# Router logits as sixteen further columns of V's and the output projection's products, with a new order of the steps per batch

### Which function is being tuned?

```python
q, k, v = (x @ q_w.T + q_b), (x @ k_w.T + k_b), (x @ v_w.T + v_b)   # split into 16 heads of 16
q, k = rope(q), rope(k)
attn = softmax(q k^T / 4) v                                # per head
x1 = layernorm(x + attn @ out_w.T + out_b)
logits = x1 @ gate_w.T                                     # 16 experts
w, idx = top_k(sigmoid(logits) normalised, 2)              # two experts, weights divided by their sum
out = layernorm(x1 + sum over the two experts of w * down(silu(gate(x1)) * up(x1)))
```

### Which lines change?

The logits are no longer computed from x1. The gate's weights, each column less its mean and with the sign turned, become 16 further columns of V's weights (so x's part of the logits falls out of V's product, 272 columns wide), and the output projection's weights times them become 16 further columns of the output projection (the attention's part). Their sum, with a bias, is kept in y_gate; the exponential takes it with the layer norm's 1/deviation as its scale. The units xt and lg and the copy x1T go; V's and the output's products are each split into two units (vv0, vv1, op0, op1), since 2 x 272 columns do not fit a bank. GpSimd gets one more small addition per batch, VectorE three more additions, ScalarE three more copies or exponentials less the copy of x1T. The wider weights are made once, in iteration 2, from two further loads. The order of the units and of ScalarE's and VectorE's work per step is new; the place in the lists and the running sums have a lag of 5 iterations in place of 6, normalising to x1 has 5 in place of 4.

```diff
-    (0, "pv3", 4), (0, "xt", 5), (0, "mt1", 3),
-    (1, "tr0", 4), (1, "tr1", 4), (1, "lg", 5), (1, "ps", 6),
-    (2, "at", 4), (2, "pv0", 3),
-    (3, "qk0", 0),
-    (4, "op", 4), (4, "pv1", 3),
-    (5, "mt0", 2), (5, "qk1", 0),
-    (6, "vv", 2),
-    (7, "pv2", 3),
+    (0, "vv1", 3), (0, "pv3", 4),
+    (1, "mt1", 3), (1, "tr0", 4),
+    (2, "tr1", 4), (2, "qk0", 0),
+    (3, "at", 4),
+    (4, "pv0", 3), (4, "op0", 4),
+    (5, "op1", 4), (5, "mt0", 2),
+    (6, "pv1", 3), (6, "ps", 5), (6, "qk1", 0),
+    (7, "vv0", 2), (7, "pv2", 3),
 ]
 NAMES = [u[1] for u in UNITS]
 LAG = {u[1]: u[2] for u in UNITS}
 BANK = {name: n % 2 for n, name in enumerate(NAMES)}
+TAKEN_IN = {name: 2 if name[:2] in ("vv", "op") else 1 for name in NAMES}
...
-        N_W_DMA = 5
+            engine.wait_ge(emptied[name], TAKEN_IN[name] * (b + 1))
+        N_W_DMA = 7
...
+            for dst, src in ((wv[:, :, 0:D], wvT.rearrange("(c p) n -> p c n", p=P)),
+                             (gw[:], gateT.rearrange("(c p) n -> p c n", p=P)),
+                             (wo_turned, wo_rows.rearrange("(c p) n -> p c n", p=P)),
+                             (wo[:, :, 0:D], woT.rearrange("(c p) n -> p c n", p=P)),
+                             (bv_cols, bv.rearrange("(c p) n -> p c n", p=P)),
+                             (bo_cols, bo_rows.rearrange("(c p) n -> p c n", p=P)), (bo_sb[:], bo)):
...
+                was_emptied(pool, b, "vv0")
+                was_emptied(pool, b, "vv1")
+                pool.tensor_tensor(xb_gate[:], x_gate[:, b % 3], bo_gate[:].unsqueeze(1).to_broadcast([P, ST, E]),
+                                   ALU.add).then_inc(s_xgb, 1)
...
-                if runs(i, 6):
-                    running_sums(i - 6)
...
+                if runs(i, 5):
+                    running_sums(i - 5)
...
-            def v_out(b):
+            def v_out(b, t):
+                name = f"vv{t}"
                 if b >= 2:
                     act.wait_ge(filled["pv3"], b - 1)
                 elif b == 0:
                     act.wait_ge(s_setup_pool, 3)
-                empty(b, "vv", V[:, b % 2, :, :, 0:DH], unit("vv").rearrange("p (t h d) -> p t h d", t=ST, h=H))
+                empty(b, name, V[:, b % 2, t, :, 0:DH], unit(name)[:, 0:D].rearrange("p (h d) -> p h d", h=H))
+                if b >= 3:
+                    act.wait_ge(s_xgb, b - 2)
+                empty(b, name, x_gate[:, b % 3, t], unit(name)[:, D:D + E])
...
-                is_filled(act, b, "lg")
+                was_emptied(act, b, "op0")
+                was_emptied(act, b, "op1")
+                act.wait_ge(s_shift, b + 1)
                 if b >= 1:
                     act.wait_ge(s_route, ROUTE_STEPS * (b - 1) + 1)
-                nc.scalar.activation(sig[:], unit("lg")[:, 0:ST * E].rearrange("p (t e) -> p t e", t=ST),
-                                     ACT.Exp, scale=-1.0).then_inc(emptied["lg"], 1)
+                for t in range(ST):
+                    nc.scalar.activation(sig[:, t], y_gate[:, t], ACT.Exp, scale=rstd[:, t:t + 1]).then_inc(s_sig, 1)
...
+                    if step == 4 and runs(i, 3):
+                        pv_out(i - 3, 0)
+                    elif step == 6:
+                        if runs(i, 2):
+                            maxima_rows(i - 2, 0)
+                        if runs(i, 3):
+                            pv_out(i - 3, 1)
                     if runs(i, 3):
                         exp(i - 3, step)
                     if step == 0:
                         if runs(i, 3):
                             maxima_twice(i - 3, 1)
+                            v_out(i - 3, 1)
                         if runs(i, 4):
                             pv_out(i - 4, 3)
                         if runs(i, 5):
-                            turned_out(i - 5, "xt", x1T[:])
+                            exp_of_logits(i - 5)
+                    elif step == 1:
                         if runs(i, 3):
                             maxima_high(i - 3, 1)
-                    elif step == 1:
-                        if runs(i, 3):
-                            maxima_rows(i - 3, 1)
                         if runs(i, 1):
                             high_plane(i - 1, 1)
                             if i - 1 in BY_ACT:
                                 stack_plane(act, i - 1, 1, 0)
                         if runs(i, 5):
-                            exp_of_logits(i - 5)
+                            normalise(i - 5)
                     elif step == 2:
+                        if runs(i, 3):
+                            maxima_rows(i - 3, 1)
+                        if runs(i, 0):
+                            exchange(i, 0)
+                    elif step == 3:
                         if runs(i, 4):
                             turned_out(i - 4, "at", attnT[:])
-                        if runs(i, 3):
-                            pv_out(i - 3, 0)
                     elif step == 4:
                         if runs(i, 2):
                             maxima_twice(i - 2, 0)
-                        if runs(i, 0):
-                            exchange(i, 0)
-                        if runs(i, 3):
-                            pv_out(i - 3, 1)
+                        if runs(i, 5):
+                            first_expert(i - 5)
                     elif step == 5:
                         if runs(i, 2):
                             maxima_high(i - 2, 0)
-                    elif step == 6:
-                        if runs(i, 2):
-                            maxima_rows(i - 2, 0)
+                    elif step == 7:
                         if runs(i, 0):
                             exchange(i, 1)
                         if runs(i, 2):
-                            v_out(i - 2)
-                    elif step == 7:
+                            v_out(i - 2, 0)
                         if runs(i, 0):
                             high_plane(i, 0)
-                        if runs(i, 4):
-                            normalise(i - 4)
                         if runs(i, 3):
                             pv_out(i - 3, 2)
-                        if runs(i, 5):
-                            first_expert(i - 5)
...
-            def add_residual(b):
-                is_filled(dve, b, "op")
+            def add_residual(b, t):
+                name = f"op{t}"
+                is_filled(dve, b, name)
                 dve.wait_ge(s_xb, b + 1)
+                dve.wait_ge(s_xgb, b + 1)
                 if b >= 1:
                     dve.wait_ge(s_x1, ST * b)
-                V_.tensor_tensor(y[:], unit("op").rearrange("p (t d) -> p t d", t=ST), xb[:],
-                                 ALU.add).then_inc(emptied["op"], 1)
+                    dve.wait_ge(s_sig, ST * b)
+                V_.tensor_tensor(y[:, t], unit(name)[:, 0:D], xb[:, t], ALU.add).then_inc(emptied[name], 1)
+                V_.tensor_tensor(y_gate[:, t], unit(name)[:, D:D + E], xb_gate[:, t], ALU.add).then_inc(emptied[name], 1)
...
+                    dve.wait_ge(s_mean, 1)
+                    for k in range(KC):
+                        V_.tensor_tensor(wv[:, k, D:D + E], ps_score[:, 0, 2, 0:E], gw[:, k, :],
+                                         ALU.subtract).then_inc(s_gate, 1)
                 for step in range(8):
                     if runs(i, 2):
                         reduce_head(i - 2, 2 * step)
-                    if step == 1 and runs(i, 4):
-                        weigh(i - 4, 0)
-                    elif step == 3:
+                    if step == 1 and runs(i, 5):
+                        order_of_chances(i - 5)
+                    elif step == 2:
+                        if runs(i, 4):
+                            weigh(i - 4, 1)
+                        if runs(i, 0) and i not in BY_DVE:
+                            turn_cos(i, 0)
+                    elif step == 3 and runs(i, 5):
+                        best_experts(i - 5)
+                    elif step == 4 and runs(i, 5):
+                        choose(i - 5)
+                    elif step == 5 and runs(i, 4):
+                        add_residual(i - 4, 1)
+                    elif step == 7 and runs(i, 0) and i not in BY_DVE:
+                        turn_cos(i, 1)
+                    if runs(i, 2):
+                        reduce_head(i - 2, 2 * step + 1)
+                    if step == 1:
+                        if runs(i, 3):
+                            maxima_split(i - 3, 1)
+                        if runs(i, 4):
+                            weigh(i - 4, 0)
+                    elif step == 2:
                         if runs(i, 5):
                             best_chances(i - 5)
-                        if runs(i, 0) and i not in BY_DVE:
-                            turn_cos(i, 0)
-                    elif step == 4 and runs(i, 4):
-                        add_residual(i - 4)
-                    elif step == 6 and runs(i, 5):
+                        if i == 2:
+                            dve.wait_ge(s_wog, 1)
```

(125 more changed lines are left out.)

13 lines of the change are left out of this document (4 added, 9 removed).

### What does the profiler show before the change?

The page is one execution under the profiler, slowest core; times in us unless marked ns, Lnnn a source line. Parts: engine busy times, 40 slices in busy tenths (PEclk is TensorE's granted clock), DMA queues, the critical chain, the costliest instruction groups (busy, mean ns, idle before and its releaser), DMA issues.

```text
span 624.8 us, 13477 instructions
## 1 busy us (share of the span) xinstructions
PE 543.4 (87%) x3919; PEld 413.0 (66%) x3919; DVE 390.6 (63%) x1103; ACT 339.0 (54%) x721; POOL 377.5 (60%) x455
## 2 busy tenths in 40 slices
PE   5388999999999999999999899833699999999792
PEld 4255677677667667677667666522588888887582
DVE  2775667787787787787777766223256556565372
ACT  2225665775775766676676666520355555542053
POOL 6625655877877877877877732543156555666153
PEclk9777999999999999999999999957699999999797
DMA  9534344556435435434423550115355555553993
GB/s 292 158 93 113 85 131 113 147 158 167 135 112 144 135 104 148 133 101 129 129 74 111 145 184 27 43 44 183 96 160 165 163 162 168 160 166 103 321 360 134
DMA packets 97319, 88.96 MB, mean 142 GB/s; under 512 B 8576, under 2 KB 87680, under 8 KB 96864
## 3 DMA queue, kind: packets, MB, share of 16 engines
q1 hardware_dynamic: 87920, 67.17, 36.4%
q0 software_dynamic: 6864, 18.82, 9.7%
q10 hardware_dynamic: 2464, 2.11, 1.2%
HBM read 39.63 MB, written 27.10 MB: 107 GB/s over the span
## 4 chain that ended last, share of the span: by engine, by line
PE 66%; DVE 10%; ACT 10%; issue 6%; DMA 3%; POOL 2%; SPq 2%; ACTq 1%; POOLq 0%; DVEq 0%
PE ps_score L1101 11%; PE ps_unit L988 9%; PE ps_score L961 7%; PE ps_max L973 6%; PE ps_unit L1008 6%; PE ps_unit L1115 5%; PE ps_unit L1030 5%; PE ps_unit L993 5%; DVE negmax L702 4%; PE ps_score L1093 3%; ACT x L560 3%; DVE attn L729 2%; PE ps_score L1128 2%; ACT probs L510 2%; PE ps_unit L1023 1%
## 5 line engine op out<-in xcount | busy, mean ns | idle before, releaser
L702 DVE TENSOR_REDUCE negmax<-ps_max 128x2 f32<-128x512 f32 x256 | 169.8, 684 | 48.3 <-PE ps_max L973 48.0
L510 ACT ACTIVATE probs<-ps_score 128x1024 f32<-128x1024 f32 x128 | 130.6, 1024 | 56.5 <-PE ps_score L961 47.6
L484 POOL DMA_INDIRECT ys_dram<-planes,answer_i x79 | 76.0, 962 | 72.1 <-issue 44.7
L973 PE MATMUL ps_max<-stacks 96*128 96x256 bf16 x512 | 100.5, 280 | 12.8 <-DMA stacks<-planes 9.0
L408 POOL DMA_INDIRECT xs_dram<-x,slot_i x64 | 63.4, 991 | 38.9 <-DVE slot_i L753 22.4
L1101 PE MATMUL ps_score<-wgu,V 128*128 x316 | 83.1, 386 | 0.0
L416 POOL TENSOR_TENSOR rope_b<-rope_b,cst 128x512 f32<-128x512 f32 x30 | 38.2, 1273 | 69.0 <-ACT rope_b L519 69.0
L961 PE MATMUL ps_score<-stacks 98*128 98x256 bf16 x512 | 78.3, 276 | 0.7 <-ACT probs L510 0.7
L973 PEld LDWEIGHTS ps_max<-stacks 96*128 96x128 bf16 x512 | 47.3, 100 | 42.0 <-DVE negmax L702 16.1
L1008 PE MATMUL ps_unit<-probs,V 128*32 128x256 f32 x1024 | 69.1, 388 | 2.0 <-ACT rope_b L519 1.7
L988 PE MATMUL ps_unit<-xT_b,wqk 128*128 128x256 f32 x240 | 61.8, 404 | 7.5 <-DMA bqk_sb<-in_bqk 5.6
(11 more groups left out here) (156 smaller groups left out, 984.2 us busy)
## 6 DMA issues: line engine op xcount, KB each, us to landing
stacks<-planes SPq DMA_DIRECT2D x372, 64.0 KB
probs<-xs_dram SPq DMA_DIRECT2D x79, 129.0 KB, 2.2
xT_b<-in_xT SPq DMA_DIRECT2D x16, 256.0 KB, 2.7
wgu<-in_gup SPq DMA_DIRECT2D x8, 512.0 KB
xn<-in_x SPq DMA_DIRECT2D x16, 256.0 KB
stacks<-ys_dram SPq DMA_DIRECT2D x3, 1024.0 KB, 12.5
wgu<-ys_dram SPq DMA_DIRECT2D x3, 1024.0 KB, 14.5
out<-x SPq DMA_DIRECT2D x6, 512.0 KB, 3.7
```

The costliest lines, as they stand in the source:

```text
L484: pool.indirect_dma_start(out=ys_dram, out_offset=bass.IndirectOffsetOnAxis(ap=answer_i[:, u4:u4 + 1], axis=0), in_=yb[:, u4, :], in_offse ...
L510: nc.scalar.activation(probs[:, slot], ps_score[:, pair % 2], ACT.Exp, scale=SCALE).then_inc(s_exp, 1)
L702: V_.tensor_reduce(negmax[:, :, h // 8, h % 8], ps_max[:, h % 2], X, ALU.max, negate=True).then_inc(s_red, 1)
L973: mm = T.matmul(ps_max[:, head % 2, qt, :], stacks[0:QROWS, b % 3, 0, head, qt * P:(qt + 1) * P], stacks[0:QROWS, b % 3, 1, head, :], star ...
```

### What were the times without the change?

| | before |
|---|---|
| time, median of 3 | 626.27 us |
| profiled execution: its own time | 626.62 us |
| profiled execution: span | 624.8 us |
| TensorE (matmul) busy | 543.4 us, 87% |
| VectorE busy | 390.6 us, 63% |
| GpSimd busy | 377.5 us, 60% |
| ScalarE busy | 339.0 us, 54% |
| chain that ended last, TensorE's share | 66% |

### What did the forecast say?

TensorE was taken to bound the part over the batches. From 626.3 us, 18 us of its work and 5 us behind the last batch came off and 2 us of fill came on: about 605 us, range 595 to 617 us.

### Faster or slower?

The kernel now needs 1.1% more time.

The changed kernel takes 633.02 us (median of four, 629.07 to 634.35) against 626.32 us: a ratio of 1.0106 with a 95% interval of 1.0073 to 1.0140. It is slower by about 1%. Its profiled execution took 629.07 us with a span of 627.2 us, so that trace is of the fastest of the four executions.

A forecast was written before the change was run, and what follows sets the result against it.

The forecast's parts named there:

- no change from waits: Loop over the batches: idle 0.30 and 0.42 us would be worth 11 us, but new tight places stand against it; 0 counted.
- 5 us less behind the last batch: GpSimd after the last batch: with the shorter lag four scatters can start at once, estimated 5 us less.
- 2 us more in the fill: Ahead of the pipeline: two further loads and the small products of iteration 2 cost about 2 us more.
- TensorE sets the pace of the loop: Part over the batches: TensorE busy 96.20 of 100 us, so an iteration is its work plus few waits.
- two tight places of the new order: Second half of Q and K waits for pv1's copy, pv2 for the exchange of halves; no time counted.
- 1.15 us less work per iteration: TensorE per batch: 0.60 and 1.06 us removed, 0.22 us added; 1.15 us taken, 18 us over sixteen batches.
- The way to the other side that the prediction named: PSUM bank waits of 2.5 us in some 16 iterations, added instructions in their path: about 645 us; chance of slower 0.07.

### Why was the prediction wrong?

605 us was forecast, with 595 to 617 us as the range; 633.02 us was measured. The forecast's sum was: 18 us less work of TensorE over 16 batches, no change from waits, 5 us less behind the last batch, 2 us more in the fill, the time until the pipeline is full. An iteration of the pipeline should have become 1.15 us shorter; it became 0.90 us longer, 23.80 us in place of 22.90 us.

**TensorE sets the pace of the loop: right.** An iteration's length is its work plus its waits, before and after, and in the changed kernel it is still the busiest engine (90.02 of 100 us, before 96.20).

**No change from waits: this is the step that failed.** The prediction named two tight places of the new order, set them off against the old order's waits without a price, and wrote "so I count nothing for waits". TensorE's waits in an iteration rose from 0.88 us to 2.42 us. The main cause of the measured outcome is one of them, 1.30 us in front of pv2, the product of the third group of heads' probabilities with V; it was one of the two places named. pv2 takes over the PSUM bank of the second half of Q and K, which is free only when VectorE has multiplied by the cosines and ScalarE has exchanged the halves. Before, TensorE had 3.36 us of other work between the two products (222.62 to 225.98 us), among it V's whole product, and the exchange ended 0.97 us before that work did. In the new order one half of V's product is left there, and that work is 1.96 us (207.44 to 209.40 us, where the wait begins). The handover also became longer: the exchange ended 4.11 us behind the start of Q's and K's product before and 5.05 us now, since the cosine stands behind a reduction for which VectorE waits. With the cosine put ahead of that reduction and the exchange ahead of an exponential in ScalarE's program, and nothing else changed, the wait was gone, an iteration took 22.54 us in place of 23.79 us, and the kernel took 619.38 us against the changed kernel's 632.18 us in the same series, and against 625.24 us of the kernel before. So this one handover made the difference between faster and slower.

**1.15 us less work per iteration: too large.** An iteration less its waits is 22.90 - 0.88 = 22.02 us before and 23.80 - 2.42 = 21.38 us after, 0.64 us less. The units themselves cost what the rows had said: 1.66 us went with the transposes of x1 and the logits' product, and the wider products take 0.11 us more each for V and the output. But the slots of other units (from an instruction's start to the next one's, less the next one's wait) grew by 0.8 us, and no bracket of a matmul marks it. One part can be read on the weight loads of the changed kernel:

```profile
205.60 1.59 PEld L1033 LDWEIGHTS ps_unit<-xT_b,wqk 128*128 128x128 f32 x8 [0.24 <-ACT outT L522]
```

This weight load of Q and K waits 0.24 us for the copy out of pv1's bank; the matmuls behind it show no bracket. In an iteration the score maxima's slots grew from 3.93 to 4.27 us, those of the attention's transposes from 0.44 to 0.60 us. That these are waits of the same kind was not tested.

**With the columns in the order of before an iteration did not shorten either**: it took 23.02 us, with 1.66 us of waits, and the kernel 622.36 us. So the new order alone is not the whole of the loss: taking out units took out time that had covered the others' handovers, and an order has to be found anew. The new order with the cosine and the exchange moved gains 0.36 us an iteration on before.

**5 us less behind the last batch: right in kind, and larger.** From the twelfth batch's product with the output's weights to GpSimd's last running sums of the routing the changed kernel made up 9.3 us. The stretch from GpSimd's last scale to those sums shrank from 10.93 to 5.63 us, the 5 us of the forecast. From the last batch's product with the output's weights to that scale it took 17.04 us in place of 20.62 us, 3.6 us less, which the forecast did not have; the cause of these stays open. At the same times of the span TensorE is busier than before, 8.39 us against 7.12 us between 400 and 410 us, and its granted clock is higher: full speed (2.4 GHz) against a mean of 0.67 of it in that stretch, and 0.84 against half speed (1.2 GHz) from 410 to 425 us. What the clock was worth was not tested.

**2 us more in the fill: about right, but not steady.** The first product with the output's weights came 1.5 us later than before in one execution and 4.5 us later in another, and 0.4 to 6.5 us later in the four variants with other orders.

Together, for the changed kernel's two profiled executions (629.07 and 632.44 us): fill +1.5 and +4.5 us, the eleven iterations behind it +10.3 us in both, end -9.3 and -9.2 us, which is the span's +2.4 and +5.8 us to within 0.3 us. The way to the other side that the prediction named, new bank waits of 2.5 us in each iteration, was the right mechanism; 1.54 us more of waits, with only 0.64 us saved, was enough. But it was not the added instructions that stood in the path, as the prediction had it there: the reduction ahead of the cosine and the exponential ahead of the exchange are instructions that the kernel before had too.

### What carries over to other kernels?

A unit that is taken off the engine that sets the pace gives its time back only as far as nothing waits in its place: before moving units that share two banks, follow each handover (last matmul, each reader in its own engine's program order, next unit on that bank) and compare it with the work that stands between. Readers of a bank that is needed soon belong ahead of work that can wait, on every engine in the chain; here two such moves were worth 12.8 us. And a small instruction set in front of a reduction that TensorE waits for can cost far more than its own length: look at what runs beside it on the other engines.

### What did the runs show of the hardware?

VectorE's odds, from which the experts are chosen, one tensor_scalar of 128 x 32 fp32 from SBUF to SBUF, took 172 ns at the median before, 439 ns in the changed kernel and 1054 ns in a variant with the cosine, the exchange and one small unit (mt1) moved, where it ended 0.03 us behind a GpSimd addition of 1.26 us that had started first. The 439 ns are of the same kind: in twelve of the changed kernel's sixteen batches the odds began while a GpSimd addition ran and ended 0.03 to 0.04 us behind it. Moved to a place where no such addition was under way they took 171 ns, also beside GpSimd's indirect DMA instructions. The reductions from PSUM beside GpSimd additions kept their 0.67 to 0.69 us. The Trainium skill says of this, in "SBUF — State Buffer", section "Who interferes with whom", that a tensor_scalar on VectorE in a two-port mode and GpSimd contend for a shared pair of ports, which whoever comes first holds for its whole instruction; the trace agrees (1.05 us in place of 0.17 us, ending with the addition), though no run here shows in which mode the odds ran.

The fill of the pipeline is not steady from execution to execution: the changed kernel reached its first product with the output's weights at 81.28 us and at 84.36 us, with a granted clock of 1.00 and 0.83 from 70 to 80 us, while its iterations took 23.80 and 23.79 us. Why the two fills differ was not tested.
